# Whole-tile instead of half-tile instructions on the hidden values of an expert layer

## The diff under test

The bias, the ReLU and the low term of a tile each become one instruction of 128 x 1024 instead of two of 128 x 512. Two pairs of PSUM banks become two tensors of 1,024 columns so that one instruction can read both. The bias waits for both halves of the up product. VectorE's piece of weights moves between the bias and the low term, and ScalarE makes its piece of weights one tile earlier. The matmuls are the same.

```diff
-        bank = [ctx.enter_context(nc.psum_tensor(f"bank{n}", [P, 512], F32)) for n in range(8)]
+        bank = [ctx.enter_context(nc.psum_tensor(f"bank{n}", [P, 512], F32)) for n in range(2)]
+        bank_pairs = [ctx.enter_context(nc.psum_tensor(f"banks{n}", [P, 1024], F32)) for n in (23, 45)]
...
-            def relu(t, n):
+            def relu(t):
-                act.wait_ge(hb_ready, t * 2 + n + 1)
+                act.wait_ge(hb_ready, t + 1)
                 after(act, y_mm, t - 1)
-                cs = slice(n * FC // 2, (n + 1) * FC // 2)
-                act.activation(ht[:, t % 2, HI, cs], hb[:, cs], ACT.Relu).then_inc(h_hi, 1)
+                act.activation(ht[:, t % 2, HI], hb, ACT.Relu).then_inc(h_hi, 1)
...
             for t in range(TILES):
-                for n in range(2):
-                    relu(t, n)
+                relu(t)
                 if 0 < t < TILES - 1:
                     rows_copy(t + 1)
-                if PIECES_FIRST + t < ALL_PIECES:
-                    weights_high(PIECES_FIRST + t)
+                if t == 0:
+                    weights_high(PIECES_FIRST)
+                if PIECES_FIRST + t + 1 < ALL_PIECES:
+                    weights_high(PIECES_FIRST + t + 1)
                 if t:
                     gated(t - 1)
...
             def down(pair, t, slot, low_pieces=None):
                 after(pe, yb_ready, t - 1)
+                pe.wait_ge(h_hi, t + 1)
+                pe.wait_ge(h_lo, t + 1)
                 for c in range(FC):
...
-                        pe.wait_ge(h_hi, t * 2 + c // (FC // 2) + 1)
-                        pe.wait_ge(h_lo, t * 2 + c // (FC // 2) + 1)
...
-            def bias(e, t, n):
-                cs = slice(n * FC // 2, (n + 1) * FC // 2)
-                dve.wait_ge(h_mm, t * 2 + n + 1)
-                after(dve, h_lo, t * 2)
+            def bias(e, t):
+                dve.wait_ge(h_mm, t * 2 + 2)
+                after(dve, h_lo, t)
...
-                dve.scalar_tensor_tensor(hb[:, cs], ps_h[t % 2][n], one(undo_up, e), b1, ALU.mult, ALU.add).then_inc(hb_ready, 1)
+                dve.scalar_tensor_tensor(hb, ps_h[t % 2], one(undo_up, e), b1, ALU.mult, ALU.add).then_inc(hb_ready, 1)
...
             for t in range(1, TILES):
                 e = number(dve, TILE_LOW, t)
-                for n in range(2):
-                    bias(e, t, n)
-                for n in range(2):
-                    hidden_lo(t, n)
+                bias(e, t)
                 if PIECES_FIRST + t < ALL_PIECES:
                     weights_low(PIECES_FIRST + t)
+                hidden_lo(t)
                 add_b2(number(dve, TILE_LOW, t - 1), t - 1)
```

More of the change, by code:

```diff
@@ L216, in adaln_moe @@
         y_sb = take([2, D])
-        bank = [ctx.enter_context(nc.psum_tensor(f"bank{n}", [P, 512], F32)) for n in range(8)]
+        bank = [ctx.enter_context(nc.psum_tensor(f"bank{n}", [P, 512], F32)) for n in range(2)]
+        bank_pairs = [ctx.enter_context(nc.psum_tensor(f"banks{n}", [P, 1024], F32)) for n in (23, 45)]
+        bank += [pair[:, half * 512:(half + 1) * 512] for pair in bank_pairs for half in range(2)]
+        bank += [ctx.enter_context(nc.psum_tensor(f"bank{n}", [P, 512], F32)) for n in (6, 7)]
         ps_hid = bank[0][0:A, 0:S]
@@ L230, in adaln_moe @@
         ps_xgt = bank[0][:].bitcast(F16)[:, 0:2 * D].rearrange("p (w k t) -> p w k t", w=2, k=KD)
-        ps_h = [[bank[2 + slot * 2 + n][:].rearrange("p (c t) -> p c t", t=P) for n in range(2)] for slot in range(2)]
+        ps_h = [pair[:].rearrange("p (c t) -> p c t", t=P) for pair in bank_pairs]
         ps_y = [bank[n][:, 0:D] for n in (6, 7)]
@@ L725, in up @@
                 pe.wait_ge(xgt_ready, t + 1)
-                after(pe, hb_ready, (t - 1) * 2)
+                after(pe, hb_ready, t - 1)
                 terms = [(w, k, a) for k in range(KD) for w, a in ((HIGH_AT, HI), (HIGH_AT, LO), (LOW_AT, HI))]
@@ L739, in up @@
                         for j, (w, k, a) in enumerate(terms):
-                            mm = pe.matmul(ps_h[slot][n][:, c % (FC // 2)], weights(pair[w], w, column(c, k), P),
+                            mm = pe.matmul(ps_h[slot][:, c], weights(pair[w], w, column(c, k), P),
                                            xgt[:, slot, a, k], start=j == 0, stop=j == len(terms) - 1)
@@ L992, in one, with hidden_lo @@
                 return table[:, bass.ds(e, 1)]
-            def bias(e, t, n):
-                cs = slice(n * FC // 2, (n + 1) * FC // 2)
-                dve.wait_ge(h_mm, t * 2 + n + 1)
-                after(dve, h_lo, t * 2)
-                b1 = one(b1s_sb, e).rearrange("p o c -> p (o c)")[:, cs].unsqueeze(2).broadcast_to([P, FC // 2, P])
-                dve.scalar_tensor_tensor(hb[:, cs], ps_h[t % 2][n], one(undo_up, e), b1, ALU.mult, ALU.add).then_inc(hb_ready, 1)
[L1002 to L1007, removed]
+            def bias(e, t):
+                dve.wait_ge(h_mm, t * 2 + 2)
+                after(dve, h_lo, t)
+                b1 = one(b1s_sb, e).rearrange("p o c -> p (o c)").unsqueeze(2).broadcast_to([P, FC, P])
+                dve.scalar_tensor_tensor(hb, ps_h[t % 2], one(undo_up, e), b1, ALU.mult, ALU.add).then_inc(hb_ready, 1)
+            def hidden_lo(t):
+                dve.wait_ge(h_hi, t + 1)
+                dve.scalar_tensor_tensor(ht[:, t % 2, LO], hb, 0.0, ht[:, t % 2, HI], ALU.max, ALU.subtract).then_inc(h_lo, 1)
             def add_b2(e, t):
@@ L1020, in _ @@
             e = number(dve, TILE_LOW, 0)
[L1021 to L1024, removed]
+            bias(e, 0)
+            hidden_lo(0)
             weights_low(3)
```

## The computation

```python
def ffn(x, W_router, b_router, W1, b1, W2, b2):      # x: 2048 x 256, hidden width 1024
    logits = flat_x @ W_router + b_router
    top_vals, top_idx = jax.lax.top_k(logits, 2)
    ...
    for e in range(8):
        h = jax.nn.relu(flat_x @ W1[e] + b1[e])
        y = h @ W2[e] + b2[e]
        final_output = final_output + y * w[:, None]   # w: this expert's router weight, or 0
    return final_output

x = x + ffn(adapter_and_layer_norm(x, itok_B_0_8, ...), ...)
```

## Baseline

| what | value |
|---|---|
| median of 3 runs | 323.36 us (322.94 to 325.93) |
| the profiled execution | 322.6 us, span 320.9 us |
| TensorE matmul busy | 283.7 us, 88% |
| VectorE busy | 214.5 us, 67% |
| ScalarE busy | 154.0 us, 48% |
| GpSimd busy | 158.6 us, 49% |
| up and down matmuls in the chain that ended last | 29% and 25% of the span |

### Profiler output for the unedited kernel

The page is one execution under the profiler, slowest core; times in us unless marked ns, Lnnn a source line. Parts: engine busy times, 40 slices in busy tenths (PEclk is TensorE's granted clock), DMA queues, the critical chain, the costliest instruction groups (busy, mean ns, idle before and its releaser), DMA issues.

```text
span 320.9 us, 10043 instructions
## 1 busy us (share of the span) xinstructions
PE 283.7 (88%) x3485; PEld 253.7 (79%) x3486; DVE 214.5 (67%) x404; ACT 154.0 (48%) x269; POOL 158.6 (49%) x149
## 2 busy tenths in 40 slices
PE   5699989483969999999999999999999999999940
PEld 3367778482969988988989889989898999999930
DVE  0178887854877687787787787778778656565610
ACT  3168873004445647456465474564655444343410
POOL 6001111144006657766767567667675867565231
PEclk9589999967789999999999999999999999999995
DMA  6999999998002323232232322322323233334121
GB/s 175 357 286 325 420 423 425 422 368 295 19 2 33 55 39 64 36 51 51 36 49 48 51 49 35 51 50 36 49 49 52 52 52 52 51 50 50 20 27 22
DMA packets 16976, 38.29 MB, mean 119 GB/s; under 512 B 4138, under 2 KB 10930, under 8 KB 14738
## 3 DMA queue, kind: packets, MB, share of 16 engines
q0 software_dynamic: 9376, 12.49, 22.8%
q1 hardware_dynamic: 5858, 19.02, 16.1%
q10 hardware_dynamic: 1712, 6.42, 5.4%
HBM read 30.65 MB, written 9.50 MB: 125 GB/s over the span
## 4 chain that ended last, share of the span: by engine, by line
PE 69%; DVE 8%; DMA 8%; issue 7%; ACT 3%; POOL 2%; DVEq 1%; ACTq 1%; SPq 1%; POOLq 0%
PE bank L740 29%; PE bank L756 25%; DMA out_rows<-row_region,scatter_idx 5%; PE bank L607 3%; PE bank L599 2%; PE bank L633 2%; DMA cond_region<-in_c_w 2%; PE bank L720 2%; PE bank L624 2%; DVE row_region L1000 2%; DVE store L988 1%; ACT store L540 1%; PE bank L591 1%; PE bank L616 1%; ACTq L321 1%
## 5 line engine op out<-in xcount | busy, mean ns | idle before, releaser
L740 PE MATMUL bank<-xs_region,store 128*128 128x128 f16 x1872 | 113.9, 222 | 9.6 <-ACT xs_region L546 4.3
L740 PEld LDWEIGHTS bank<-xs_region,store 128*128 x1872 | 108.5, 99 | 15.6 <-issue 14.8
L756 PE MATMUL bank<-store 128*128 x936 | 108.6, 273 | 0.0
L756 PEld LDWEIGHTS bank<-store 128*128 128x128 f16 x936 | 89.8, 98 | 10.5 <-issue 0.2
L441 POOL DMA_INDIRECT out_rows<-row_region,scatter_idx x39 | 63.5, 1627 | 25.0 <-issue 14.9
L429 POOL DMA_INDIRECT xs_region<-xn_dram,gather_idx x39 | 38.6, 989 | 73.6 <-ACT row_region L561 62.8
L1000 DVE SCALAR_TENSOR_TENSOR row_region<-bank,undo_up,b1s_sb 128x512 f32<-128x512 f32 x78 | 56.2, 748 | 18.3 <-PE bank L740 16.5
L553 ACT ACTIVATE store<-row_region 128x512 f16<-128x512 f32 x78 | 49.2, 630 | 31.0 <-DVE row_region L1000 30.0
L988 DVE SCALAR_TENSOR_TENSOR store<-store,scale x32 | 41.3, 1291 | 33.9 <-ACT store L540 32.8
L561 ACT ACTIVATE row_region<-row_region,xs_region 128x256 f32<-128x256 f32 x39 | 19.9, 509 | 78.2 <-DVE row_region L1013 75.9
L1006 DVE SCALAR_TENSOR_TENSOR store<-row_region,store 128x512 f16<-128x512 f32 x78 | 53.4, 696 | 2.2
(11 more groups left out here) (135 smaller groups left out, 163.7 us busy)
## 6 DMA issues: line engine op xcount, KB each, us to landing
store<-in_w SPq DMA_DIRECT2D x10, 1024.0 KB, 30.9
store<-in_w ACTq DMA_DIRECT2D x6, 1024.0 KB, 10.6
store<-in_x SPq DMA_DIRECT2D x8, 256.0 KB, 5.7
cond_region<-in_c_norm SPq DMA_DIRECT2D x8, 256.0 KB, 7.6
xn_dram<-xs_region POOLq DMA_DIRECT2D x8, 256.0 KB, 7.3
cond_region<-in_b SPq DMA_DIRECT2D x1, 1024.0 KB, 23.2
xs_region<-xn_dram,gather_idx POOLq DMA_INDIRECT x39, 2.9
xs_region<-gates_dram,gather_idx POOLq DMA_INDIRECT x39, 2.8
```

The costliest lines, as they stand in the source:

```text
L740: mm = pe.matmul(ps_h[slot][n][:, c % (FC // 2)], weights(pair[w], w, column(c, k), P), xgt[:, slot, a, k], start=j == 0, stop=j == len(te ...
L756: mm = pe.matmul(ps_y[slot], ht[:, slot, a, c], weights(pair[w], w, W1N + c * D, D), start=c == 0 and a == HI and w == HIGH_AT, stop=c == ...
```

## Timing with the edit

Change in run time: +5.6%.

The changed kernel takes 342.17 us (median) against 323.15 us for the kernel before: ratio 1.0563, 95% interval 1.0457 to 1.0668, so it is slower by about 5.6%. The forecast was 347 us, 338 to 353. The profiled execution took 342.4 us, with a span of 340.7 us against 320.9 us.

What follows compares the result with a forecast made beforehand. TensorE paced the tile loop, but the copy behind full-width bias and ReLU would make it wait: 36 x 0.65 = 23 us, plus 1 us at either end, on the kernel before gave 347 us, range 338 to 353 us.

Steps and rivals of the forecast that it cites:

- The chain: Tile-loop round: up product, bias, ReLU, copy, next up product take 6.40 us, about 6.35 us with overlap, against 5.70 us.
- The ends: Outside the 36 rounds, first bias and last low term also wait for whole tiles: about 1 us more at either end.
- The step that failed: Fixed costs of half instructions and VectorE's wait for ScalarE's split piece lie on engines with idle time: counted as nothing.
- The way out: Wide bias and ReLU together about 0.7 us cheaper: copy within down product, about 322 us; chance of within 1% 0.04.

## Afterwards

### Why the prediction was right, and where its sum was off

**The cause.** The change is slower because ScalarE copies a tile's transposes only behind the ReLU of the tile whose up product has just ended, and a full-width bias and a full-width ReLU, neither of which can start until both halves are multiplied, now stand ahead of that copy. TensorE's down product is over by then, and the next up product waits for the copy. With the copy alone moved ahead of the ReLU, and every wide instruction kept, the kernel fell from 342.2 to 315.6 us, and a late round (from one up product to the next) from 6.17 to 5.53 us. This also says what the cause is not: instructions that read two banks, and a down product that waits for whole-tile terms, do no harm while the copy is early. The 36 rounds between the up products of tiles 2 and 38 then took 200.45 us, and 201.34 us in a kernel with all instructions in halves and the weight pieces in the same order.

**The chain was the right one, and 0.18 us too long.** The forecast put a round at 6.35 us; it is 6.17 us in a late stretch. The bias was priced at 1.29 us after a weight piece of that width, and took 1.284 us. The ReLU was priced at 1.15 us after ScalarE's weight piece, and took 1.057 us: the piece and the ReLU have the same width, and the piece alone multiplies by a scale that differs by instruction. From the copy's end to TensorE's start the forecast took 0.39 us from one middle round; it is 278.42 - 278.14 = 0.28 us where TensorE has been waiting. The 36 rounds were forecast to add 36 x 0.65 = 23.4 us and added 16.4 us. Of the 7.0 us between them, 4.6 us come from the changed kernel's round, 6.22 us on average and not 6.35, and 2.4 us from the kernel before, whose round was 5.77 us on average: the forecast took the 5.70 us of one late round for all 36.

**The ends, and luck.** About 1 us more was forecast at either end; with that the forecast's own terms give 323.4 + 23 + 2 = 348 us, 1 us more than the 347 it states. From the first up product to that of tile 2 it was 1.8 us. At the end the stretch was 1.8 us shorter: scatters of output rows follow each other there. Before, the last scatter started at 314.44 us, 4.6 us after its rows were scaled; after, at 334.29 us, 1.4 us after. As the traces read, the slower rounds had left fewer of them waiting, and that hid the later last low term; no run tested it. Ahead of the first up product the profiled execution lost another 3.4 us, in work that the change does not touch and for which the forecast had no term. That these made up for half of what the rounds were short of the forecast is luck; without them the forecast would have been about 8 us too high, and not 5.

**The step that failed.** The forecast counted nothing for what the change removes, the fixed costs of the half instructions and VectorE's wait for ScalarE's part of a weight piece, because these lie on engines with idle time. For the fixed costs that holds as an account of this change: by their means two half biases took 2 x 748 = 1,496 ns (1.41 us where one followed the other at once) and a whole one takes 1,284, two half ReLUs 1,260 and a whole one 1,057, and the kernel is slower all the same. The Trainium skill ("VectorE: DVE Perf Modes", section "The TRN2 errata") says that operations of VectorE and ScalarE whose source is in SBUF pay a fixed extra latency per instruction, so that one large operand pays it once. The trace agrees for the ReLU, which reads SBUF: one instruction is 0.20 us cheaper than two. The bias, which reads PSUM, saves as much by its means, 0.21 us; here both were bought with an overlap worth more.

For VectorE's wait the step is wrong. ScalarE makes the high term of a weight piece and VectorE the low one from it, in most tiles. VectorE's wait for the high term, 29.9 us in the middle of the loop, was on the path: it made the first half's bias late, so that both half biases ran one after the other at the end of the up product, and the overlap that the forecast took for the state of the kernel before was missing in such rounds of the middle and there in the late ones. With the pieces alone moved, and all instructions in halves, the kernel took 317.35 us, ratio 0.9799 to the kernel before (0.9702 to 0.9896), and VectorE had no wait left that is put down to ScalarE's part of a piece there (6.1 us of its waits for pieces name no releaser). The change thus holds a gain of 2% and a loss: by the ratios the wider instructions cost 1.0563 / 0.9799 = 1.078 against that kernel, or about 25 us, and the net is the 19 us measured. What the wider instructions would cost with the pieces unmoved was not run.

**The way out that did not happen.** To come out even, the wide bias and ReLU would have had to be about 0.7 us cheaper than their neighbours in width. They were 0.1 us cheaper. With the bias alone back in halves the chain lost 0.53 us (1.284 - 0.749), a late round fell by 0.45 us, from 6.17 to 5.72, and the time to 323.4 us. That this is level with the kernel before (ratio 0.9965, 0.9919 to 1.001) is a coincidence: this kernel keeps the gain of the moved pieces, and with them it is still 6.0 us slower than the one in halves (317.35 us). Which of the whole ReLU, the whole low term and the waits for whole tiles costs these 6.0 us was not run apart.

### What to carry to other kernels

Before two instructions are merged to save fixed cost, look at what overlaps the first of them and at what stands behind the second in its engine's queue: a merged instruction can be cheaper and still release its reader later. If the reader behind it does not need it, as the copy here, put the reader ahead of it; that turned the same wide instructions from 5.6% slower to 2.4% faster than the kernel before. VectorE's busy time falls in both cases (from 214.5 us to 199.0 and 198.7 us), so judge by the wait that ends last in the round.

### What was not expected of the hardware

- A ScalarE ReLU of 128 x 1024 from float32 to float16 takes 1,057 ns, and a scaled copy of the same width 1,148 ns, with the scale taken from a table by expert. What makes the 91 ns was not tried.
- TensorE started 0.28 us after the copy's end when it had been idle for the copy, and 0.38 us after it in a late round with the bias in halves, where the down product ended 0.01 us ahead of the start. The next round was 5.72 us there, and a late one 5.53 us with the copy ahead of the ReLU, so a copy that is nearly covered went with 0.19 us a round; whether that is all the copy's was not tested.
